# Query-key stage of a transformer layer: turning, logs and norms moved within its loop, and the last four tiles of the FFN before it finished inside that loop

## The edit

In the stage, the transposes of tile n + 1 stand between the projections of k and q of tile n instead of behind them. Logs and norms of tile n stand in pass n, in the order half the logs, norms, half the logs; the copies and maxima are halved in the same way, and pass 9 is gone. On ScalarE the turned rows of n + 1 are copied right after the square of k. Tile n + 2 is normalised at the end of pass n. The four last FFN tiles are no longer finished before the stage: each `shift` stands at the head of one of the first four passes on ScalarE, each `finish` in two halves behind the keeps on VectorE, with its statistics, and the gains of the last two tiles follow there. The first tile is normalised and turned inside the last steps of the FFN's pipeline. What each instruction computes is the same; the deviations are taken in five parts instead of two.

```diff
--- before.py
+++ after.py
@@ -387,6 +387,8 @@
                                 stage["feature_weights"](pe)
                             if first and n == 20:
                                 stage["feature_bias_product"](pe)
+                            if first and n == JOBS + 1:
+                                stage["first_turn"](pe)
                         if first:
                             stage["tensor"](pe)
 
@@ -499,6 +501,8 @@
                                     global_activation(b, GLOBAL_STEPS[b].index(n))
                             if n < JOBS:
                                 first_gelu(n, 0)
+                            if first and n == JOBS:
+                                stage["deviations"](act, 0)
                             if 1 <= n < JOBS + 1:
                                 j = n - 1
                                 act.wait_ge(l2_done, MCH * (j + 1))
@@ -517,14 +521,10 @@
                                 keep_normed(tile)
                             if first and n == 18:
                                 stage["weights_high"](act)
-                            if first and n == JOBS + 2:
-                                stage["deviations"](act, 0)
-                            if first and n == JOBS + 3:
-                                stage["x_highs"](act, 0)
-                            if n >= 4 and order[n - 4][1] == CYCLES - 1:
+                            if n >= 4 and order[n - 4][1] == CYCLES - 1 and not (first and order[n - 4][0] >= TILES_B):
                                 shift(order[n - 4][0])
                         if first:
-                            stage["scalar"](act)
+                            stage["scalar"](act, shift)
 
                     if first:
                         @block.gpsimd
...
@@ -672,10 +672,10 @@
                             dve.wait_ge(inner, beta_done)
                             ts(minus_beta, beta, -1.0, None, ALU.mult).then_inc(gains_done, 1)
 
-                        def finish(tile):
+                        def finish(tile, blocks=range(BLK_T)):
                             if last and tile >= 2:
                                 dve.wait_ge(stored[tile % 2], 16 * (tile // 2))
...
@@ -730,7 +730,7 @@
                                 rotate(n - 3)
                             if 3 <= n < JOBS + 3 and order[n - 3][1] == 1:
                                 first_couplings(n - 3)
-                            if 3 <= n < JOBS + 3 and order[n - 3][1] == 2:
+                            if 3 <= n < JOBS + 3 and order[n - 3][1] == 2 and not (first and order[n - 3][0] >= TILES - 2):
                                 last_coupling(n - 3)
                             if n == GLOBAL_STEPS[1][-1] + 1:
                                 base_of(1)
@@ -740,19 +740,26 @@
                                 stage["weights_low"](dve)
                             if first and n == 21:
                                 stage["feature_bias"](dve)
-                            if first and n == JOBS + 2:
+                            if first and n == JOBS + 1:
                                 stage["reciprocals"](dve, 0)
                                 stage["normalise"](dve, 0)
-                            if first and n == JOBS + 3:
                                 stage["normalise"](dve, 1)
-                            if n >= 4 and order[n - 4][1] == CYCLES - 1:
+                            if n >= 4 and order[n - 4][1] == CYCLES - 1 and not (first and order[n - 4][0] >= TILES_B):
                                 finish(order[n - 4][0])
                                 if first:
                                     dve.wait_ge(final_done, 2 * BLK_T * (order[n - 4][0] + 1))
                                     stage["aggregate"](dve, order[n - 4][0])
                         if first:
-                            stage["x_lows"](dve, 0)
-                            stage["vector"](dve)
+                            def late_finish(tile, blocks):
+                                finish(tile, blocks)
+                                if blocks[-1] < BLK_T - 1:
+                                    return
+                                dve.wait_ge(final_done, 2 * BLK_T * (tile + 1))
+                                stage["aggregate"](dve, tile)
+                                if tile < TILES - 2:
+                                    last_coupling(order.index((tile + 2, CYCLES - 1)))
+
+                            stage["vector"](dve, late_finish)
 
                     if first:
                         @block.sync
...
+
...
+                    def first_turn(pe):
+                        pe.wait_ge(stage["g_act"], 3 * BATCH)
+                        turn(pe, 0)
+
                     def on_tensor(pe):
...
-                        pe.wait_ge(stage["g_act"], 3 * BATCH)
-                        turn(0)
-                        for n in range(STAGES + 1):
-                            if n < STAGES:
-                                pe.wait_ge(x_low_ready, 2 * (n + 1))
-                                project(n, 0)
-                            if n > 0:
-                                logs(n - 1)
-                            if n < STAGES:
-                                project(n, 1)
+                        for n in range(STAGES):
+                            pe.wait_ge(x_low_ready, 2 * (n + 1))
+                            project(n, 0)
                             if n + 1 < STAGES:
-                                turn(n + 1)
-                            if n > 0:
-                                norms(n - 1)
+                                turn(pe, n + 1)
+                            project(n, 1)
+                            logs(n, 0)
+                            norms(n)
+                            logs(n, 1)
...
                     def deviations(act, part):
-                        low, high = ((0, early_blocks), (early_blocks, NBLK))[part]
+                        low, high = std_parts[part]
...
@@ -1153,42 +1160,45 @@
                                                  stage["ps_turn"][:, pair, :, :].rearrange("p j (h c) -> p h j c", h=HALVES),
                                                  ACT.Copy).then_inc(x_high_ready, 1)
 
-                    def on_scalar(act):
-                        def splits(n, which):
-                            part, ready = 2 * which, (k_high_ready, q_high_ready)[which]
-                            square, square_ready = ((k_sq(n), k_sq_ready), (q_sq(), q_sq_ready))[which]
-                            source = (k32(n), q32())[which]
+                    def on_scalar(act, shift):
+                        def square(n, which):
+                            target, ready = ((k_sq(n), k_sq_ready), (q_sq(), q_sq_ready))[which]
                             act.wait_ge(kept, 4 * n + 2 * which + 2)
                             if which == 0:
                                 count(act, log_product, GROUPS * (n - 1))
                             else:
                                 count(act, norm_product, n)
-                            nc.scalar.activation(square, source, ACT.Square).then_inc(square_ready, 1)
+                            nc.scalar.activation(target, (k32(n), q32())[which], ACT.Square).then_inc(ready, 1)
+
+                        def high(n, which):
                             if n >= 2:
                                 act.wait_ge(split_stored[n % 2], 16 * 12 * (n // 2))
-                            nc.scalar.activation(split[:, n % 2, part, :, :], source, ACT.Copy).then_inc(ready, 1)
-
-                        def keep_logs(n):
-                            if n >= 2:
+                            nc.scalar.activation(split[:, n % 2, 2 * which, :, :], (k32(n), q32())[which], ACT.Copy)\
+                                .then_inc((k_high_ready, q_high_ready)[which], 1)
+
+                        def keep_logs(n, i):
+                            if n >= 2 and i == 0:
                                 act.wait_ge(log_stored[n % 2], 16 * (n // 2))
-                                act.wait_ge(log_max, n - 1)
-                            for i in range(HALVES):
-                                for q in range(2):
-                                    s = GROUPS * n + 2 * i + q
-                                    act.wait_ge(log_product, s + 1)
-                                    nc.scalar.activation(logs_of(n)[:, 2 * q + i, :], log_bank(s), ACT.Copy).then_inc(log_kept, 1)
-
-                        for n in range(STAGES + 1):
-                            if n < STAGES:
-                                splits(n, 0)
-                            if n > 0:
-                                keep_logs(n - 1)
-                            if n == 0:
-                                deviations(act, 1)
-                            if n < STAGES:
-                                splits(n, 1)
+                                act.wait_ge(log_max, 2 * (n - 1))
+                            for q in range(2):
```

(106 more changed lines are left out.)

## The program it belongs to

```python
x = x + 0.5 * ffn(layernorm(x))
x = x + attention(layernorm(x))
x = x + 0.5 * ffn(layernorm(x))

def attention(x):                       # 16 heads of 16, 24 features
    q, k, v = split(x @ Wqkv.T + b)
    for t in (q, k):                    # "logs": the log features
        th = t * sqrt(scale)
        log_feat = th @ proj.T - 0.5 * sum(th * th)   # "norms": the sum, for q
        stab = max(log_feat)            # for k over all rows of a head
    ...                                 # windowed softmax, feature sums, output

def ffn(x):                             # three cycles, h the coupling net
    for _ in range(3):
        x = x + coupling(h(x), global_net(mean(x))) * twist(x)
```

## Baseline

| | |
|---|---|
| median of 3 runs | 1219.29 us (1214.42 to 1219.4) |
| the profiled execution | 1217.39 us, its span 1215.7 us |
| busy share of the span | PE 86%, VectorE (DVE) 60%, ScalarE (ACT) 55% |
| window 310 to 330 us (20 us, close to one tile's pass) | PE 15.07, DVE 8.01, ACT 6.62, GpSimd 3.84 us busy, clock 0.83 |
| mean of one, stage: keep; square; high copy; `x_highs`; `x_lows` | 0.81; 1.06; 1.04; 0.58; 0.69 us |
| copy of one log bank; maxima of a tile; four normalisings; 16 norm matmuls | 0.59; 2.28; 1.37; 1.85 us |

### One profiled run, no edit

The page is one execution under the profiler, slowest core; times in us unless marked ns, Lnnn a source line. Parts: engine busy times, 40 slices in busy tenths (PEclk is TensorE's granted clock), DMA queues, the critical chain, the costliest instruction groups (busy, mean ns, idle before and its releaser), DMA issues. The chain is left out here.

```text
span 1215.7 us, 39623 instructions
## 1 busy us (share of the span) xinstructions
PE 1045.2 (86%) x17006; PEld 684.3 (56%) x17006; DVE 732.8 (60%) x1694; ACT 665.6 (55%) x1316; POOL 172.6 (14%) x193
## 2 busy tenths in 40 slices
PE   4999973676785999999999999999999997799983
PEld 3454431333343677777777767777777775454441
DVE  6386897334334565656565656565656563258586
ACT  4676865333333545454545454545464543686787
POOL 2100000222222121212121221212121210000000
PEclk9999985888886899999999999999999999899987
DMA  6000000324243111111111111101111100000011
GB/s 215 1 1 1 1 1 1 130 104 153 102 161 109 38 34 39 34 38 34 35 37 36 37 45 26 48 25 47 25 47 25 47 4 2 1 1 1 18 53 69
DMA packets 87005, 55.47 MB, mean 46 GB/s; under 512 B 54704, under 2 KB 79280, under 8 KB 85680
## 3 DMA queue, kind: packets, MB, share of 16 engines
q1 hardware_dynamic: 86832, 52.95, 14.5%
HBM read 27.50 MB, written 25.17 MB: 43 GB/s over the span
## 5 line engine op out<-in xcount | busy, mean ns | idle before, releaser
L1961 DVE TENSOR_TENSOR feats<-pair,gmask 128x1024 f32<-128x1024 f32 x120 | 147.0, 1225 | 147.0 <-PE pair L1627 147.0
L1845 ACT ACTIVATE probs<-pair 128x1024 f32<-128x1024 f32 x120 | 122.0, 1017 | 159.4 <-PE pair L1703 158.5
L1941 DVE TENSOR_REDUCE neg_max<-pair 128x4 bf16<-128x640 f32 (+1 forms) x128 | 103.8, 811 | 49.7 <-PE pair L1579 39.6
L360 PE MATMUL ffn_ps<-ffn_act,packed 128*128 128x512 f32 x192 | 100.5, 648 | 0.0
L1460 POOL TENSOR_TENSOR qf_low<-qf,qf_high 128x512 f16<-128x512 f32 x32 | 37.3, 1165 | 391.4 <-ACT qf_high L1830 391.4
L322 PE MATMUL ffn_ps<-xn_ch,packed 128*128 128x512 f32 x192 | 92.6, 606 | 0.0
L1627 PE MATMUL pair<-qf_high,kf_high 32*128 32x128 f16 x992 | 90.3, 215 | 1.7 <-DVE v_ext L1912 0.5
L1627 PE MATMUL pair<-qf_high,kf_low 32*128 32x128 f16 x992 | 89.9, 215 | 0.0
L1627 PE MATMUL pair<-qf_low,kf_high 32*128 32x128 f16 x992 | 89.9, 215 | 0.0
L1654 PE MATMUL ps_local<-probs,v_ext 128*32 128x128 f32 x1984 | 68.8, 279 | 8.7 <-ACT probs L1845 7.9
L1003 POOL TENSOR_TENSOR qk_split<-ffn_yz,qk_split 128x1024 f16<-128x1024 f32 x16 | 34.0, 2122 | 290.6 <-ACT qk_split L1169 290.6
(11 more groups left out here) (255 smaller groups left out, 2509.2 us busy)
## 6 DMA issues: line engine op xcount, KB each, us to landing
log_blk<-log_k SPq DMA_DIRECT2D x32, 256.0 KB, 3.0
x_tok<-L_attn_x_dram SPq DMA_DIRECT2D x8, 512.0 KB, 8.4
k_strips<-qk_split SPq DMA_DIRECT2D x32, 128.0 KB, 3.0
q_strips_high<-qk_split SPq DMA_DIRECT2D x32, 128.0 KB, 2.3
q_strips_low<-qk_split SPq DMA_DIRECT2D x32, 128.0 KB, 2.3
log_k<-ffn_yz SPq DMA_DIRECT2D x4, 1024.0 KB, 3.9
log_k<-ffn_y_next SPq DMA_DIRECT2D x4, 1024.0 KB, 3.9
k_mix<-k_strips SPq DMA_DIRECT2D x32, 128.0 KB, 2.9
```

The costliest lines, as they stand in the source:

```text
L360: nc.tensor.matmul(ps2[:, :], w2[:, k, :], act1[:, k, :], start=(k == 0), stop=(k == MCH - 1)).then_inc(l2_done, 1)
L1845: nc.scalar.activation(probs[:, g, :, :, :].rearrange("p h s q -> p (h s q)"), src.rearrange("p h s q -> p (h s q)"), ACT.Exp)\
L1941: nc.vector.tensor_reduce(neg_max[:, GS * half:GS * (half + 1), ROWS * rows:ROWS * (rows + 1)] .rearrange("p g b -> p b g"), pairs[Q_PAIR[ ...
L1961: m = nc.vector.tensor_tensor(feats[:, g, :, :, :].rearrange("p h s q -> p h (s q)"), src.rearrange("p h s q -> p h (s q)"), flat(gmask[:, ...
```

## Expected

It took q's round trip, leaving PE idle 3.96 us, to bound each pass; 188 plus 4 x 17.5, 3 x 14 and 17 ends at about 317, gain 48, taken as 43: 1176 us, range 1162 to 1197.

## Timing with the edit

Faster: a run takes 4.4% less time than it did.

| | before | after |
|---|---|---|
| median of 5 runs | 1219.29 us (1214.42 to 1220.48) | 1163.68 us (1162.63 to 1169.5) |
| profiled execution, its span | 1217.39 us, 1215.7 us | 1169.5 us, 1167.8 us |
| start of the first k projection; end of the last maxima | 205.4; 365.6 us | 191.3; 316.4 us |
| from the end of the last maxima to the end of the span | 850.1 us | 851.4 us |

The ratio is 0.9557 (95% interval 0.9536 to 0.9579), a gain of 55.6 us by the medians. The profile holds 47.9 us of it, since the profiled execution is the slowest of the five (the other four took 1162.6 to 1164.8). All that it holds, 49.2 us, lies ahead of the last maxima; behind them nothing is gained.

What follows compares the result with a forecast made beforehand.

Steps and rivals of the forecast that it cites:

- What the wait consisted of: Ahead of each k projection: q projected, kept, squared, then ACT's copy and DVE's low parts, with PE idle 3.96 us.
- What removes the wait: In each pass, copy and low parts leave the round trip and run under the projection of q.
- A late pass at the high clock, 14 us: Stage passes after the first four: k, turns, q, wait of about 2.8, norms, logs; about 13.5, say 14 us.
- The first four passes at 17.5 us, with VectorE the limit: First four stage passes: DVE also finishes an FFN tile, about 4.3 us, and sets about 17.5 us a pass.
- The start at 188 and the end at 317 us: First low parts at 188, an estimated 16 us earlier; last maxima end at about 317 instead of 365.6.
- The allowance of 5 us for unseen waits: Whole stage: of the summed gain of 48 us only 43 was taken, for waits not seen.
- Rest unchanged: Behind the stage: attention and the second FFN stay as they are.
- The way to the slower side: Every stage pass: crowded DVE keeps PE at low clock, 25 us a pass, kernel 1242 us; slower given 0.03.

## Afterwards

### Why the prediction was right, and where its steps were off

It forecast 1176 us with a range of 1162 to 1197; 1163.68 was measured, in the range and near its low end. **The main cause of the gain is the one it named:** in the kernel before, TensorE waited 3.96 us in nearly every pass of the query-key stage for the low parts of the next tile's rows, and then ran the k projection at half clock (5.2 us, against 2.6 at full clock). With turning and logs both put back where they were, and only the finishing left inside the loop, the wait came back at 3.96 us and the kernel took 1204.9 us against 1163.7: about 41 of the 55.6 us. That kernel still normalised a tile earlier, so the earlier normalising is not the cause. With only the finishing put back ahead of the loop it took 1176.8 us, so that part is worth 13 us (15 us in the old loop: 1204.9 against 1219.8).

- **What the wait consisted of.** The prediction named the projection, the keep and the square of q, then ScalarE's copy and the low parts. It left out a step: the square of q has one buffer, and in the kernel before it could start only when the norms of the tile before were done. There the keep of q ended at 275.07 us, and ScalarE began the square at 276.88, released by the norm matmuls, so 1.8 us of the way lay in waiting for the norms. No run moved the norms alone, so what that is worth isn't shown.
- **What removes the wait.** The prediction gave all of it to turning a tile ahead. That step was wrong as a statement of the cause. With the transposes, copies and low parts put back behind the projection of q, but logs and norms in their own tile, the kernel took 1152.5 us, 11 us less than the change (0.947 of the kernel before against 0.956). Logs and norms in their own tile put about 4 us of TensorE work between the last use of q and the next k, and in the late passes that alone covers the copy and the low parts, but for 0.21 us. Turning ahead with the logs a pass late took 1161.9 us, with no wait ahead of k in the late passes; whether the transposes' place does that or ScalarE's copy ahead of the square of q, which moved with them, was not run apart. In the late passes each part alone is enough, and together they gain nothing more: the change moved the transposes away from the one place where they would have covered the wait for the square of q.
- **A late pass at the high clock, 14 us.** Undersized: 16.1, 14.6 and 16.1 us in the profile. The wait left, 0.95 us ahead of the norms, was foreseen, but the half clock behind it was not: 0.57, 0.50, 0.50 and 0.73 in the four stretches of two microseconds after it. The stated terms of a pass also add up to 12.9 us, not to 13.5. With that wait filled by idle matmuls a pass took 13.1 us at clock 1.00 and the kernel 1153.2 us, so this wait and its clock cost about 10 us net. The estimate was good for a clock that the kernel didn't get.
- **The first four passes at 17.5 us, with VectorE the limit.** Oversized: 15.2, 17.2, 16.7 and 14.6 us. VectorE was busy for 10.7, 14.8, 15.0 and 11.2 us of them and TensorE for 14.2, 14.9, 15.4 and 13.7 us. VectorE is near the limit in two passes only, where the wait ahead of the norms grew to 2.31 and 1.30 us; in the others it is again TensorE at a lowered clock.
- **The start at 188 and the end at 317 us.** The first low parts came at 189.9 (14.2 us earlier than before, where 16 were estimated), the first projection at 191.3 and the end at 316.4 in the profile. Seven passes were put at 4 x 17.5 + 3 x 14 = 112 us and took 110.6 (191.31 to 301.94), since the two misses above cancel, which is luck; the last pass with its maxima was put at 17 and took 14.5.
- **The allowance of 5 us for unseen waits** was not needed: with the sum of 48 us as it stood the forecast would have been 1171. The profiled execution gained 47.9 us; the other four of the changed kernel are 5 to 7 us shorter, at a granted clock of 0.948 to 0.953 instead of 0.944. No profile of these was taken, so where they are shorter isn't shown.
- **Rest unchanged.** Nearly right: 850.1 and 851.4 us behind the last maxima. About 2 us are given back at its start: the first matmul of attention, which waits for the last stored q strips, comes 11.3 us after the maxima instead of 9.2.
- **The way to the slower side** (low clock in every pass, 25 us a pass) did not come; the low clock came in part of each pass only (0.80 to 0.85 on average), and no pass took more than 17.2 us.

How much of the 41 us is clock? Filling the wait of the kernel before with idle matmuls, no dependence changed, gave 18.4 us, seven passes with 2.5 us less in the k projection; so nearly half of what the reordering brought could be had by keeping TensorE busy. The rest, by difference, is the wait itself and the shorter end; the changed kernel still ran in part at the low clock, so this split is rough. The Trainium skill, in "TensorE: Matmul & The Clock Gate", section "Wait — 56ns, not 53.3ns?", gives start-to-start times of 426.7 ns at 1.2 GHz and 215.7 ns at 2.4 GHz for 512 columns; the trace agrees, with twelve matmuls of the k projection in 5.2 us before and in 2.6 us (286.68 to 289.29, transposes next) after.

### What to carry to other kernels

Two changes that each cover the same wait don't add up: ask, for each, whether the other already does it, and where the moved work would cover another wait. Here the transposes were worth more in front of the norms than in front of the q projection. On TensorE a wait may not be done when it ends: here half clock could follow it, so look at the granted clock behind each wait. Before an order of work is changed for a clock that falls, try idle matmuls in the wait, which show what the clock alone is worth. And judge an order of work by the waits left, not by the share of busy time, which reads 94% in a pass that runs at half clock for part of it.

### What the runs showed of the hardware that was not expected

**A short wait can be enough.** In a late pass of the changed kernel TensorE waited 0.95 us and was busy for all the rest. The granted clock stood at 1.00 in the two microseconds that held the wait, and at 0.57, 0.50, 0.50 and 0.73 in the next four stretches of two. With the wait filled by six useless matmuls it stayed at 1.00.

**But the length of a wait doesn't decide it.** With the finishing of the FFN tiles put back ahead of the stage, the same wait of 0.94 us stood in every late pass. The clock fell after every second one, and the passes took 14.5 and 12.9 us in turn; in the changed kernel it fell after each, with passes of 16.1 and 14.6 us. With sixteen useless matmuls in the 3.96 us wait of the kernel before, waits of 1.51 and 0.49 us were left in a pass, and the clock was 1.00 all through. With only the turning put back, the clock did not fall after a first wait of 2.44 us but did after a second (0.66 and 0.50 in the four microseconds from 220 us), and waits of 0.21 and 0.41 us in the late passes were followed by no fall.

What the waits that count have in common stays open. The 0.95 us wait stands right ahead of the sixteen norm matmuls of 8 columns each, the 1.51 us wait between matmuls of 512 columns, and no run changed that alone.
